# Graph network on one core: the last layer's scores from three bf16 key rows, with twelve dense tiles

## The edit

In layer 3 a dense score is a query's number plus a key's number. Before, TensorE made the key's part by a float32 product of hT with a matrix whose columns are all alike, after it had transposed h into hT. Now the 4096 key numbers are read back from the table, transposed once, split by VectorE into three bf16 parts, written to DRAM and read again as three rows; one bf16 product of a 3 x 128 matrix of ones with 512 columns of these rows makes a chunk's part. Layer 3 has a plan of its own: tiles 0 to 10 and 31 are dense (12), 20 are sparse, and the plan is laid out for a step of 2.05 us in place of 2.7. VectorE copies every third chunk of transposed probabilities from PSUM, which ScalarE did for all. The two extra tiles need masks: these are made first, in the loop that finishes layer 0, so that loop has mask gathers at t = 0, 4, 8 and 12 (before: 0 and 9) and mask activations at t = 4, 8 and 12 (before: 6). In both kernels one more mask is made right after the loop.

```diff
+HEAD3 = 11
...
-    def __init__(self, tiles, step_us):
+    def __init__(self, tiles, head, step_us):
...
-        self.dense = list(range(HEAD)) + [LAST]
-        self.sparse = [t for t in range(HEAD, tiles) if t != LAST]
+        self.dense = list(range(head)) + [LAST]
+        self.sparse = [t for t in range(head, tiles) if t != LAST]
...
-    plan = Plan(T, 2.7)
+    plans = {1: Plan(T, HEAD, 2.7), 2: Plan(T, HEAD, 2.7), 3: Plan(T, HEAD3, 2.05)}
...
+        EXTRA = HEAD3 - HEAD
...
+        f2_dram = nc.dram_tensor("f2_rows", (3, N), BF16).ap()
+        f2_rows = hT[0:3, 0:N // 2].bitcast(BF16)
+        f2_parts = hT[0:T, N // 2:N // 2 + 3 * P // 2].bitcast(BF16).rearrange("t (c p) -> t c p", c=3)
+        f2_rest = hT[0:T, N // 2 + 2 * P:N // 2 + 3 * P]
+        f2_ones = sb("f2_ones", [3, P], BF16)
...
+        def mask_tile(m):
+            return HEAD + m if m < EXTRA else m - EXTRA if m < EXTRA + ND - 1 else LAST
...
+        def copied(layer, g):
+            if layer == 3 and g % 3 == 2:
+                return pT_moved, g // 3 + 1
+            return pT_copied2, chunks_before(layer) + g + 1 - ((g + 1) // 3 if layer == 3 else 0)
...
@@ sync engine, sparse(): stores of the two extra masks; the key numbers' rows @@
+                for m in range(EXTRA):
+                    sp.wait_ge(mask_made, 2 * (m + 1))
+                    sp.dma_start(mask_rows[mask_tile(m)], masks[m % 2]).then_inc(mask_stored[m % 2], 16)
...
+                        columns = W3R if layer == 3 else D
+                        rows_c = tables[layer][1 + c * T * P // 4:1 + (c + 1) * T * P // 4, 0:columns]
+                        sp.dma_start(hs_rows[:, c * T // 4:(c + 1) * T // 4, 0:columns], rows_c.rearrange("(t p) d -> p t d", p=P))\
                             .then_inc(hs_in[c], 16)
+                    if layer == 3:
+                        sp.wait_ge(f2_split, 1)
+                        sp.dma_start(f2_dram.rearrange("c (t p) -> t c p", p=P), f2_parts).then_inc(f2_stored, 16)
+                        sp.wait_ge(f2_stored, 16)
+                        sp.dma_start(f2_rows, f2_dram).then_inc(f2_in, 16)
...
@@ gpsimd, sparse() @@
-                def gather_mask(n):
-                    if n == 0:
+                def gather_mask(m):
+                    if m == 0:
                         pool.wait_ge(node0_ready, 1)
                     else:
 
-                        pool.wait_ge(mask_made, 2 * n)
-                    node = bass.IndirectOffsetOnAxis(ap=node0[:, plan.dense[n]:plan.dense[n] + 1], axis=0)
+                        pool.wait_ge(mask_made, 2 * m)
+                    node = bass.IndirectOffsetOnAxis(ap=node0[:, mask_tile(m):mask_tile(m) + 1], axis=0)
                     pool.indirect_dma_start(landing, None, adj, node).then_inc(landing_in, 16)
...
-                    if t == 0:
-                        gather_mask(0)
-                    if t == 9:
-                        gather_mask(1)
+                    if t in (0, 4, 8, 12) and t // 4 <= EXTRA + 1:
+                        gather_mask(t // 4)
...
-                            gather_mask(2)
+                            gather_mask(EXTRA + 2)
                         if layer == 1 and (g + 10) % 8 == 0 and 3 <= (g + 10) // 8 < ND:
-                            gather_mask((g + 10) // 8)
+                            gather_mask(EXTRA + (g + 10) // 8)
...
@@ tensor engine, dense_scores, transpose_probs, weigh_values, before the steps of layer 3 @@
                     def dense_scores(g):
                         n, c = divmod(g, 8)
-                        if n == 0:
+                        if n == 0 and layer < 3:
                             pe.wait_ge(hT_copied, 8 * (layer - 1) + c + 1)
+                        if g == 0 and layer == 3:
+                            pe.wait_ge(f2_ones_ready, 1)
+                            pe.wait_ge(f2_in, 16)
                         if g >= 2 or layer >= 2:
 
                             pe.wait_ge(s_used, first + g - 1)
@@ -872,22 +913,24 @@
                         if layer == 2 and g == 0:
                             pe.wait_ge(delta_used, T)
                             pe.wait_ge(rowT_copied, LONGER + ND)
-                        lhs = qT[n] if layer == 2 else w_a2[:, :]
                         if c == 0:
                             pe.wait_ge(mask_in[n % 2], 16 * mask_loads(layer, n))
-                        pe.matmul(bank, lhs, part, start=True, stop=False)
+                        if layer == 2:
+                            pe.matmul(bank, qT[n], part, start=True, stop=False)
+                        else:
+                            pe.matmul(bank, f2_ones[:, :], f2_rows[:, c * 512:(c + 1) * 512], start=True, stop=False)
                         pe.matmul(bank, ident_b[:, :], masks[n % 2][:, c * 512:(c + 1) * 512], start=False, stop=True)\
                             .then_inc(s_ready, 1)
 
                     def transpose_probs(g):
                         n, c = divmod(g, 8)
                         if g == 0:
-                            pe.wait_ge(hT_copied, 8 * layer)
+                            pe.wait_ge(*((f2_split, 1) if layer == 3 else (hT_copied, 8 * layer)))
                         if g >= 2:
 
-                            pe.wait_ge(pT_copied2, first + g - 1)
+                            pe.wait_ge(*copied(layer, g - 2))
                         if c % 2 == 0:
-                            pe.wait_ge(exp_ready, 4 * ND * (layer - 1) + 4 * n + c // 2 + 1)
+                            pe.wait_ge(exp_ready, 4 * dense_before(layer) + 4 * n + c // 2 + 1)
                         for b in range(4):
                             j = 4 * c + b
...
-                        pe.wait_ge(pT_copied2, first + g + 1)
+                        pe.wait_ge(*copied(layer, g))
...
+                    if layer == 3:
+                        for c in range(4):
+                            pe.wait_ge(hs_in[c], 16 * layer)
+                        for h in range(2):
+                            pe.wait_ge(*copied(2, plans[2].chunks - 1 - h))
+                        pe.transpose(ps_big[0:T, 2, 0:P], hs_rows[:, :, D], ident[:, :]).then_inc(f2T_ready, 1)
...
@@ scalar engine: make_mask, the loop of layer 0, the steps @@
-                def make_mask(n, halves=(0, 1)):
+                def make_mask(m, halves=(0, 1)):
+                    n = m - EXTRA
                     if n < ND and 0 in halves:
-                        act.wait_ge(landing_in, 16 * (n + 1))
-                    if n >= 2 and 0 in halves:
-                        act.wait_ge(s_used, 8 * (n - 1))
-                        act.wait_ge(mask_stored[n % 2], 16 * stores_before(n, n % 2))
+                        act.wait_ge(landing_in, 16 * (m + 1))
+                    if m >= 2 and 0 in halves:
+                        if n >= 2:
+                            act.wait_ge(s_used, 8 * (n - 1))
+                        act.wait_ge(mask_stored[m % 2], 16 * stores_before(m, m % 2))
                     big = REFERENCE_BIG if n == ND - 1 else MASK_BIG
                     for half in halves:
                         part = slice(half * N // 2, (half + 1) * N // 2)
-                        act.activation(masks[n % 2][:, part], landing[:, part], ACT.Copy, bias=-big, scale=big)\
+                        act.activation(masks[m % 2][:, part], landing[:, part], ACT.Copy, bias=-big, scale=big)\
                             .then_inc(mask_made, 1)
...
-                    if t == 6:
-                        make_mask(0)
-                make_mask(1)
+                    if t in (4, 8, 12) and t // 4 <= EXTRA + 1:
+                        make_mask(t // 4 - 1)
+                make_mask(EXTRA + 1)
...
-                        if g + 2 < 8:
+                        if g + 2 < 8 and layer < 3:
                             copy_group(g + 2)
-                        if 0 <= g - 11 < CHUNKS:
+                        if 0 <= g - 11 < plan.chunks and copied(layer, g - 11)[0] is pT_copied2:
...
@@ vector engine @@
+                    def move_probs(g):
+                        dve.wait_ge(pT_ready2, first + g + 1)
+                        dve.wait_ge(pv_done2, first + g - 1)
+                        dve.tensor_copy(pT[:, g % 2, :], ps_big[:, 2 + g % 2, :]).then_inc(pT_moved, 1)
...
+                    if layer == 3:
+                        dve.memset(f2_ones[:, :], 1.0).then_inc(f2_ones_ready, 1)
+                        dve.wait_ge(f2T_ready, 1)
+                        f2_cols = ps_big[0:T, 2, 0:P]
+                        step(dve.tensor_copy(f2_parts[:, 0, :], f2_cols))
+                        step(dve.tensor_tensor(f2_rest, f2_cols, f2_parts[:, 0, :], ALU.subtract))
+                        step(dve.tensor_copy(f2_parts[:, 1, :], f2_rest))
+                        dve.tensor_tensor(f2_parts[:, 2, :], f2_rest, f2_parts[:, 1, :], ALU.subtract).then_inc(f2_split, 1)
...
+                        if 0 <= g - 11 < plan.chunks and copied(layer, g - 11)[0] is pT_moved:
```

(86 more changed lines are left out.)

39 lines of the change are left out of this document (19 added, 20 removed).

## The program it belongs to

```python
h = relu(layernorm(x)); x = x + max_over_neighbours(h)              # layer 0
h = relu(layernorm(x)); x = x + mlp(softmax(mask(q @ k.T)) @ v)     # layer 1
h = relu(layernorm(x)); x = x + softmax(mask(leaky(head(h)))) @ h   # layer 2
h = relu(layernorm(x))                                              # layer 3
g = h @ W
e = (g @ a1)[:, None] + (g @ a2)[None, :]    # one number per query, one per key
e = where(adj > 0, leaky_relu(e, 0.2), -9e15)
x = x + elu(softmax(e, axis=1) @ g)
```

## The kernel as it stood

| | |
|---|---|
| time, median of 3 runs | 1328.87 us (1326.3 to 1334.83) |
| profiled execution: own time; span | 1325.7 us; 1323.9 us |
| busy PE, DVE, ACT, POOL | 703.4, 941.5, 729.7, 912.2 us |
| mean granted TensorE clock | 0.958 |
| loop that finishes layer 0 for tiles 0 to 15 | about 420 to 525 us |
| layer 3: its table stored; first and last gather | 1074.5; about 1074.5 and 1305.8 us |

### Profiler output for the unedited kernel

The page is one execution under the profiler, slowest core; times in us unless marked ns, Lnnn a source line. Parts: engine busy times, 40 slices in busy tenths (PEclk is TensorE's granted clock), DMA queues, the critical chain, the costliest instruction groups (busy, mean ns, idle before and its releaser), DMA issues.

```text
span 1323.9 us, 15130 instructions
## 1 busy us (share of the span) xinstructions
PE 703.4 (53%) x4092; PEld 517.4 (39%) x4092; DVE 941.5 (71%) x2725; ACT 729.7 (55%) x1551; POOL 912.2 (69%) x964
## 2 busy tenths in 40 slices
PE   0000000000000034668899874899999759999985
PEld 0000000000000023346677673477776635767774
DVE  6999869887750632558799774888888637676764
ACT  6634343432030144438687764787887547677762
POOL 1777777777766773776677654777777557777776
PEclk9999999999999999989999985999999869999997
DMA  9988877873138621745556133333232344434321
GB/s 319 327 295 286 263 239 250 281 261 113 46 101 261 119 87 49 241 146 172 201 173 209 50 132 94 116 86 117 84 116 56 101 105 116 117 86 116 85 53 44
DMA packets 100816, 202.31 MB, mean 153 GB/s; under 512 B 17701, under 2 KB 47401, under 8 KB 95609
## 3 DMA queue, kind: packets, MB, share of 16 engines
q1 hardware_dynamic: 64760, 114.31, 25.1%
q0 software_dynamic: 31808, 84.90, 23.4%
q10 hardware_dynamic: 4160, 2.10, 0.5%
HBM read 174.48 MB, written 26.76 MB: 152 GB/s over the span
## 4 chain that ended last, share of the span: by engine, by line
POOL 28%; PE 20%; DVE 17%; issue 15%; DMA 11%; ACT 9%; POOLq 0%; ACTq 0%; SPq 0%; DVEq 0%
POOL adj_groups L668 13%; POOL work L607 7%; PE ps_acc L905 6%; DMA work<-table,early_slots 6%; PE ps_big L878 5%; DVE rows L1405 3%; PE ps_big L893 3%; DVE work L1707 3%; POOL sorted_rows L617 3%; POOL work L647 3%; ACT work L1160 2%; DMA adj_groups<-in_adj_dram,node 2%; POOL out_dram L636 2%; DVE work L1699 1%; DVE work L1673 1%
## 5 line engine op out<-in xcount | busy, mean ns | idle before, releaser
L668 POOL DMA_INDIRECT adj_groups<-table,rows x480 | 455.4, 949 | 164.7 <-issue 144.3
L607 POOL DMA_INDIRECT work<-table,early_slots x256 | 246.2, 962 | 112.8 <-issue 105.3
L905 PE MATMUL ps_acc<-hs_rows,pT 128*128 128x128 f32 x1920 | 265.4, 283 | 19.5 <-DVE u_s L1726 11.7
L905 PEld LDWEIGHTS ps_acc<-hs_rows,pT 128*128 128x128 f32 x1920 | 243.6, 199 | 21.9 <-issue 21.8
L1648 DVE CUSTOM_DVE_ANT_0 work<-ps_big,adj_groups 128x512 f32<-128x512 f32 x240 | 164.7, 687 | 95.8 <-ACT adj_groups L1153 74.1
L1055 ACT ACTIVATE hT<-adj_groups,minus_half 128x4096 bf16<-128x4096 int32 x32 | 118.7, 3708 | 161.9 <-DMA adj_groups<-in_adj_dram 161.8
L1168 ACT ACTIVATE pT<-ps_big 128x512 f32<-128x512 f32 x240 | 143.0, 596 | 107.1 <-PE ps_acc L905 102.9
L1366 DVE FIND_INDEX8 found_at<-ones,adj_groups 128x8 uint32<-128x520 int32 x256 | 177.0, 693 | 0.0
L893 PEld LDWEIGHTS ps_big<-ident,work 128*128 128x128 f32 x960 | 122.6, 145 | 106.3 <-ACT pT L1168 58.8
L725 PE MATMUL ps_big<-onehot_b,before_b 128*128 128x400 bf16 x2 | 0.8, 514 | 292.9 <-DVE onehot_b L1436 292.9
L893 PE MATMUL ps_big<-ident,work 128*128 128x128 f32 x960 | 148.5, 279 | 12.6 <-ACT pT L1168 12.6
(11 more groups left out here) (226 smaller groups left out, 1368.6 us busy)
## 6 DMA issues: line engine op xcount, KB each, us to landing
adj_groups<-in_adj_dram SPq DMA_DIRECT2D x32, 2048.0 KB, 9.5
adj_groups<-mask SPq DMA_DIRECT2D x20, 1024.0 KB, 4.9
mask<-adj_groups SPq DMA_DIRECT2D x10, 1024.0 KB, 4.1
adj_groups<-table,rows POOLq DMA_INDIRECT x480
hs_rows<-table SPq DMA_DIRECT2D x12, 512.0 KB, 6.5
work<-table,early_slots POOLq DMA_INDIRECT x256
rows<-sorted_rows SPq DMA_DIRECT2D x1, 2304.0 KB, 16.0
rows<-in_x_dram SPq DMA_DIRECT2D x4, 512.0 KB, 6.1
```

What stands on the lines that cost most here:

```text
L607: pool.indirect_dma_start(early_rows[:, b, k, :], None, tables[0], bass.IndirectOffsetOnAxis(ap=early_slots[:, b, k:k + 1], axis=0))\
L668: pool.indirect_dma_start(gathered[k % 3][:, s * width:(s + 1) * width], None, tables[layer], bass.IndirectOffsetOnAxis(ap=rows[:, t, s:s ...
L905: mm = pe.matmul(ps_acc[:, 0:D], pT[:, g % 2, b * P:(b + 1) * P], hs[:, j, :], start=(j == 0), stop=(j == T - 1))
```

## Timing with the edit

Run time went up by 5.9%.

| | before | after |
|---|---|---|
| time, median | 1328.73 us (1326.3 to 1334.83, 4 runs) | 1406.6 us (1404.62 to 1409.2, 4 runs) |
| ratio, 95% interval | | 1.0594 [1.0566, 1.0621] |
| span of the profiled execution | 1323.9 us | 1405.2 us |
| loop that finishes layer 0: ScalarE from tile 4's row to the last row | 471.5 to 522.4: 51 us | 473.5 to 570.7: 97 us |
| issue of the last store of layer 3's table, VectorE's start on the first and on the last dense score, end | 1072.2, 1084.1, 1277.2, 1323.9 | 1118.8, 1139.4, 1363.9, 1405.2 |

The change costs 78 us by the medians. The two profiled spans differ by 81 us: 46 of them lie in the loop and 35 in layer 3. The chain of waits in the loop after (start us, us, what) answers to the earlier trace rows: each mask is followed by GpSimd's issue of the next mask's gather (L670), then that of a tile (L687), whose data take 7 to 8 us where they took 3.5.

What follows compares the result with a forecast made beforehand. TensorE and GpSimd were taken to pace layer 3, ScalarE's chain the loop finishing layer 0. Loop 46 us longer, layer 3 7 shorter: net 39, less a little for overlapping gathers, gave 1363 us, between 1342 and 1381.

Steps and rivals of the forecast that it cites:

- the overlap in the loop: Loop that finishes layer 0: gathers may overlap, so a little comes off the net 39 us; forecast 1363 us.
- The 7 us of layer 3: Layer 3: gains about 7 us, certainly not over 20, from shorter steps set against a start about 6 us later.
- The loop that finishes layer 0, forecast 46 us longer: Layer 0's finishing loop: gaps and masks 34 us, queueing behind the mask 12 us, together 46 us longer.
- a tile's rows queue behind the mask's 2 MB: Layer 0's finishing loop: rows probably land 3 to 5 us later each time, 12 us in all.
- TensorE and GpSimd both set the pace: Layer 3 before: TensorE busy throughout and GpSimd issuing a gather every 1.25 us both set the pace.
- 80 steps of 2.5 us against 96 of 2.0 us: Layer 3's dense chunks: 96 would take 192 us where 80 took 200.
- ScalarE and VectorE change little, so steps of 2.0 us: Layer 3: ScalarE at 1.95 and VectorE at 1.87 us per chunk change little, so steps of 2.0 us.
- TensorE's 1.85 us a chunk: Layer 3: float32 products' 1.03 us of a 2.5 us chunk become 0.38 us, so TensorE needs about 1.85 us.
- the exchange of 19 gathers for two more dense tiles: Layer 3: GpSimd loses 19 gathers, 24 us, and no longer holds the end; dense chunks rise from 80 to 96.
- The start, forecast 6 us later: Layer 3, before the first score: transpose, split, store and reload of the key numbers cost about 6 us.

## Review

### Why the prediction was right about the loop and wrong about layer 3

The forecast was slower, 1363 us with a range up to 1381; measured were 1406.6 us. The way was right, the size short by 44 us. Layer 3 accounts for 42 of them: it was forecast 7 us shorter and was 35 us longer. Another 5 us are the overlap in the loop that the forecast took off its sum of 1368 us and that did not come; the medians differ by 3 us less than the two profiled spans, from which these parts are read. The 7 us of layer 3 do not follow from the forecast's own terms either: 8 us less in the steps and 6 us more at the start leave 2.

**The loop that finishes layer 0, forecast 46 us longer: right, it was 46.** The main cause of the measured outcome is here. GpSimd's program order puts the gather of mask m behind the activation of mask m - 1, and the rows of the next tile behind that gather. Before, it ran ahead of ScalarE, and the one mask gather within the loop's tail met slack. After, it stood 43 us before three of these gathers. ScalarE had nothing to do meanwhile; the three gaps from the end of the mask to the next tile's row are 13.7, 13.3 and 10.8 us, for instance 483.8 to 497.5 us. In each, the last gather of rows lands 7.3 to 8.4 us after its issue, in place of 3.5 us. With the mask gathers moved three tiles later, all work kept, the loop fell from 97 to 67 us and the kernel to 1375.6 us: 31 us are the place of the gathers. Of the 16 us that remain over before, 7 are the two further activations of 3.6 us; another 7 are ScalarE's wait for VectorE's moments, which fell from 40.4 to 10.9 us where it was 4.0 before, and 2 us stay unexplained. That a tile's rows queue behind the mask's 2 MB was in the forecast, read from one wait of 7.1 us. The Trainium skill's page "DMA: Bandwidth & Descriptors", section "Two DMAs through the same engine are not ordered", says that the descriptors of one queue of one DMA engine start in order; by that rule the tile's rows start behind the mask's, and the landing of 7.3 to 8.4 us against 3.5 agrees. Two gathers that merely shared the DMA engines could look the same; no run tells these apart.

**"TensorE and GpSimd both set the pace" of layer 3: relieving TensorE alone gained nothing.** TensorE was busy 40.0 us of 40 before, but with the new product as the only change the kernel took 1327.6 us against 1331.7 for before on the same chip (ratio 0.998), and layer 3 exactly 251.7 us again. What TensorE gained was idle time: GpSimd's 192 issues (160 gathers and 32 stores) of 1.25 us come to 240 us, and 91% of layer 3's chain of waits in that kernel is GpSimd's. No run relieved GpSimd alone. The forecast counted 80 steps of 2.5 us against 96 of 2.0 us as a gain of 8 us; the shorter step was bought where it was not needed.

**"ScalarE and VectorE change little, so steps of 2.0 us": the step of the argument that failed.** The step was 2.36 us. With 95 steps in 224.5 us where before 79 took 193.1, the dense scores took 31 us longer, and not 8 us less. The forecast added up busy time and found each engine below 2.0 us; it took no account of waits that stand in an engine's fixed order. VectorE's copy of every third chunk takes only 0.69 us, but it waits in line for TensorE's transposes and weighings: 42.5 us over the layer, in which VectorE's own score work, for which TensorE waits, stands still. With all copies on ScalarE, which has less room, a step took 2.18 us, layer 3 267.2 us, and the kernel 1390.8 us. The copies cost 16 us of the kernel's time (19 us of layer 3 in the two traces), and about 11 us with ten dense tiles (1338.7 against 1327.6).

**TensorE's 1.85 us a chunk was too small as well.** The forecast took 1.03 us of busy time off 2.5 us and put 0.38 us in its place. But a product's busy time overlaps that of the next one. From start to start, the float32 product and the mask's product were 0.86 us apart (before, 1210.84 to 1211.70 us) and the new one and the mask's 0.32 us (changed kernel, 1285.61 to 1285.93); and the eight products ahead of the score took 0.99 us in place of 0.89. A step without work for a sparse tile fell from 2.41 us (before, 1210.84 to 1213.25) to 1.97 us (without VectorE's copies, 1305.16 to 1307.13): 0.44 us were saved and not 0.65, which makes 2.06 us of 2.5. Without the copies a step took 2.18 us, and TensorE was busy 39.15 us of 40. At that, 96 chunks take 209 us, more than before's 193.

So the exchange of 19 gathers for two more dense tiles moved the end from GpSimd to the dense chunks. Layer 3 took 267.2 us with twelve dense tiles and all copies on ScalarE, and 251.7 us with ten: 15.5 us. These two kernels also differ in the plan (2.05 and 2.7 us a step), so that the share of the two tiles alone was not measured. With VectorE's copies in both, and the same two plans, the difference is 22 us by the medians (1406.6 less the loop's 46 less 1338.7) and 29 us by layer 3 of the traces (286.4 and 257.0).

**The start, forecast 6 us later: 9.** The first score comes 20.6 us behind the table's last store, where it came 11.9 us behind it. Transpose, split, store and reload took 5.5 us (1132.05 to 1137.50), as forecast. What the forecast left out is that TensorE now waits for all four quarters of the read-back: it starts 10.7 us after the read-back's issue (1121.36 to 1132.05), where it started 4.0 us after it with the first quarter (1074.54 to 1078.56). Before's own transposes, 3.0 us ahead of the first product, fell away. With ten dense tiles and copies on ScalarE this delay was hidden entirely; with twelve it should lie on the path, as the chain then runs through the dense chunks; no run took it away there.

**The plan for 2.05 us.** The plan places the work of the sparse tiles among the dense chunks, by steps that are assumed to take 2.05 us. With ten dense tiles this error cost 26 us (1364.9 against 1338.7), since GpSimd stood 37 us for VectorE. With twelve it cost nothing that was measured (1407.8 us at 2.5 us against 1406.6), since there the dense chunks set the end: at 2.5 us GpSimd's last gather was issued 26 us ahead of the last dense score. GpSimd's wait of 40 us for VectorE in the changed kernel suggested otherwise, but it was off the path that set the end.

### What to carry to other kernels

When work is added to a fixed sequence, look first at what the engine that runs ahead must wait for: one dependence on the engine behind, placed before the feed of the next tile, can undo the whole lead, and then costs its round trip each time. Adding up busy time gives a lower bound of a step and not its length; an operation given to an engine that has room brings its waits with it, and those stand before work that others need. A full engine (40.0 of 40 us) need not be the one that sets the end: relieve it alone first, in a kernel of its own, before other parts are laid out for the time it is thought to give.

### What the runs showed of the hardware

A bf16 product with 3 rows takes as long as one with 128 rows: 384 and 390 ns for 512 columns in the kernel after. The Trainium skill's page "TensorE: Matmul & The Clock Gate", section "Why this matters for your kernels", says that a single matmul of 32 rows takes the time of one of 128; the trace agrees, down to 3 rows. What is saved here is the float32 product's two records of 594 ns a chunk, not the rows. Between the two products their order shows (kernel after, PEld and then PE: start us, us of each; in brackets the idle time before): the mask's weights are loaded at 1285.92 us, 0.31 us behind the start of the product ahead of it and 0.01 us ahead of their own product.

```profile
1285.61 0.09 PEld L921 LDWEIGHTS ps_big<-hT,f_ones 3*128 3x128 bf16 x1 [0.17 <-issue]
1285.92 0.10 PEld L922 LDWEIGHTS ps_big<-adj_groups,ident_b 128*128 128x128 bf16 x1 [0.23 <-issue]
1285.94 0.57 PEld L936 LDWEIGHTS ps_big<-ident,work 128*128 128x128 f32 x4
```

```profile
1285.61 0.39 PE L921 MATMUL ps_big<-hT,f_ones 3*128 3x512 bf16 x1
1285.93 0.39 PE L922 MATMUL ps_big<-adj_groups,ident_b 128*128 128x512 bf16 x1
1286.15 0.60 PE L936 MATMUL ps_big<-ident,work 128*128 128x128 f32 x4
```

Behind the float32 product, in the kernel before, the same weights were loaded 0.42 us ahead of their product, while the product ahead of it was still at work. Why the load is not pulled ahead behind the 3-row product no run shows.

```profile
1223.54 1.02 PE L878 MATMUL ps_big<-hT,w_a 128*128 128x512 f32 x2
1223.98 0.10 PEld L879 LDWEIGHTS ps_big<-adj_groups,ident_b 128*128 128x128 bf16 x1 [0.24 <-issue]
1224.40 0.38 PE L879 MATMUL ps_big<-adj_groups,ident_b 128*128 128x512 bf16 x1
```

TensorE's granted clock is 0.50, the 1.2 GHz level, at the start of layer 3. It fell before that, at about 1109 us, while the last rows of layer 2 were stored and TensorE was busy less than half of the time, and came back at about 1160 us, 20 us after the first score (kernel after, busy time by engine, then the clock):

```profile
1100.00:1120.00 20.00, 9.36 (x46) 7.41 (x44) 12.79 (x40) 9.07 (x44) 6.80 (x7) 0.67 0.06 21
1120.00:1140.00 20.00, 2.10 (x4) 0.52 (x5) 1.68 (x6) 0.96 (x2) 13.66 (x15) 0.50 0.62 155
1140.00:1160.00 20.00, 17.58 (x45) 6.61 (x45) 12.32 (x33) 13.03 (x23) 15.12 (x17) 0.50 0.40 106
1160.00:1180.00 20.00, 18.84 (x133) 14.87 (x137) 14.30 (x39) 15.49 (x31) 13.89 (x15) 1.00 0.36 103
```

In the kernel before, the clock was back at about 1083 us, 1 us ahead of its first score. This does not explain the longer layer 3: the first 12 steps behind the first score took 18.8 us at the low clock (1139.4 to 1158.2) and 19.7 us before (1084.1 to 1103.8). What the low clock costs by itself was not tried.
